# End of the second attention round by token halves: top-eight tiles first, ties on VectorE, sparse products and one whole feed-forward pass per half

### What does this kernel compute?

```python
# block B, src = layernorm(x); b=4, s=512, d=128, 16 heads of 8
dense = softmax(q @ k.T / sqrt(8)) @ v @ out_proj_w.T + out_proj_b
aw = softmax((src @ Qp_w.T + Qp_b) @ (src @ Kp_w.T + Kp_b).T / sqrt(64))
kk = max(1, int(s * 0.2))                       # 102 of 512 are kept in each row
topv, topi = top_k(aw, kk)                      # of equal values the earlier index is kept
sparse = zeros_like(aw).at[bi, si, topi].set(topv)
sparse = sparse / (sum(sparse, -1) + 1e-9) @ (src @ Vp_w.T + Vp_b)
x1 = layernorm(src + sigmoid(lam) * dense + (1 - sigmoid(lam)) * sparse)
ff = relu(x1 @ ff1_w.T + ff1_b) @ ff2_w.T + ff2_b
x = x + layernorm(x1 + ff)
# then x = x + routed_ffn(layernorm(x))         # block F2
```

### Which lines change?

Tiles 0 and 1 are now found by `top`, tiles 2 and 3 by tests (the other way round before). The tests are laid over steps 1 to 35 (to 32 before), the top pieces over steps 4 to 37 (6 to 40 before). The update on GpSimd has one dependent operation fewer for most tests. The tie work leaves GpSimd apart from marking, and VectorE finishes each tile (`keep_bits`). Transposes of tiles 0 and 1 run in step 38, their products, projection, sum and variance in step 39, ahead of the round's last context. Behind the round, `hidden` is split in `into` and `out_of` for each half: half 0 goes through norm and into the feed-forward before the products of tiles 2 and 3. F1 has its halves interleaved too, with 4 matmuls on zeros where 14 were.

```diff
-EARLY, LATE = (0, 1), (2, 3)
-TOP_TILES = LATE
-BIT_TILES = EARLY
+TOP_TILES, BIT_TILES = (0, 1), (2, 3)
+BITS = range(len(BIT_TILES))
 
...
-FIRST_TOP, LAST_TOP = 6, 40
-FIRST_TEST, LAST_TEST = 1, 32
+FIRST_TOP, LAST_TOP = 4, 37
+FIRST_TEST, LAST_TEST = 1, 35
 VALUES_IN, BIAS_IN = 5, 12
 RAMP_WARM = (0, 1, 1, 1, 1, 1)
-WARM = {"start": 14, "first": 4, "step": 2, "end": 3, "context": 2, "norm": 10, "F1": 14, "sparse_qk": 2, "sparse": 10, "L1": 24}
+WARM = {"start": 14, "first": 4, "step": 2, "end": 3, "context": 2, "norm": 10, "F1": 4, "sparse_qk": 2, "sparse": 6, "L1": 24}
 
 
 
...
 
-            out = {1: [("sparse_scores", 1)], VALUES_IN: [("project_v", "B"), ("sparse_v", "B")], BIAS_IN: [("bias", "B")]}
+            out = {1: [("sparse_scores", 0)], VALUES_IN: [("project_v", "B"), ("sparse_v", "B")], BIAS_IN: [("bias", "B")]}
             for n in range(TOP_PIECES):
                 step = FIRST_TOP + n * (LAST_TOP - FIRST_TOP) // TOP_PIECES
                 out.setdefault(step, []).append(("top", n))
             for n in range(TESTS):
-                for b in BIT_TILES:
+                for b in BITS:
                     step = FIRST_TEST + (2 * n + b) * (LAST_TEST - FIRST_TEST) // (2 * TESTS)
                     out.setdefault(step, []).append(("test", (n, b)))
                     out.setdefault(step, []).append(("level", (n, b)))
-            for b in BIT_TILES:
-                for n, name in enumerate(("least", "ties", "last_kept")):
-                    out.setdefault(LAST_TEST + 2 * n + b, []).append((name, b))
-                out.setdefault(LAST_TEST + 6 + b, []).append(("sparse_keep", (b,)))
-            out.setdefault(ROUND_END + 3, []).append(("context_turn", ("B", 0)))
-            out.setdefault(max(TURN_AT), []).append(("sparse_keep", LATE))
+            for b in BITS:
+                out.setdefault(LAST_TEST + b, []).append(("least", b))
+            out.setdefault(LAST_TEST + 2, []).extend([("keep_top", ()), ("keep_bits", 0)])
+            out.setdefault(LAST_TEST + 3, []).extend([("sparse_turn", 0), ("sparse_turn", 1), ("keep_bits", 1)])
+            out.setdefault(ROUND_END + 2, []).extend([
+                ("context_turn", ("B", 0)), ("sparse_out", 0), ("project_out", ("B", 0)), ("add_sparse", 0),
+                ("sparse_out", 1), ("add_sparse", 1), ("variance", ("L1", 0))])
             return out
 
         
...
                     normalise("F1")
-                    piece("turn", "F1")
+                    piece("turn", ("F1", 0))
+                    piece("turn", ("F1", 1))
                     piece("route", "F1")
-                    piece("hidden", "F1")
+                    piece("into", ("F1", 0, range(FT)))
+                    piece("into", ("F1", 1, range(FT // 2)))
+                    piece("out_of", ("F1", 0))
+                    piece("into", ("F1", 1, range(FT // 2, FT)))
+                    piece("out_of", ("F1", 1))
                     for h in range(2):
                         piece("update", ("F1", h))
                         piece("variance", ("B", h))
                     normalise("B")
-            piece("project_out", ("B", 0))
             piece("context_turn", ("B", 1))
-            for i in EARLY:
+            for i in BIT_TILES:
                 piece("sparse_turn", i)
             piece("project_out", ("B", 1))
-            for i in LATE:
-                piece("sparse_turn", i)
-            for h in range(2):
-                for i in tiles_of(h):
-                    piece("sparse_out", i)
-                piece("variance", ("L1", h))
-            normalise("L1")
-            piece("turn", "L1")
-            piece("hidden", "L1")
-            for h in range(2):
-                piece("update", ("L1", h))
-                piece("variance", ("L2", h))
-                piece("normalise", ("L2", h))
-                piece("variance", ("F2", h))
+            piece("normalise", ("L1", 0))
+            piece("turn", ("L1", 0))
+            piece("into", ("L1", 0, range(FT)))
+            for i in BIT_TILES:
+                piece("sparse_out", i)
+                piece("add_sparse", i)
+            piece("variance", ("L1", 1))
+            piece("out_of", ("L1", 0))
+            piece("update", ("L1", 0))
+            piece("normalise", ("L1", 1))
+            piece("turn", ("L1", 1))
+            piece("into", ("L1", 1, range(FT)))
+            piece("out_of", ("L1", 1))
+            piece("variance", ("L2", 0))
+            piece("normalise", ("L2", 0))
+            piece("variance", ("F2", 0))
+            piece("update", ("L1", 1))
+            piece("variance", ("L2", 1))
+            piece("normalise", ("L2", 1))
+            piece("variance", ("F2", 1))
             normalise("F2")
-            piece("turn", "F2")
+            piece("turn", ("F2", 0))
+            piece("turn", ("F2", 1))
...
                 col = slice(b, b + 1)
+                now, then = n % 2 * 2 + b, (n + 1) % 2 * 2 + b
+                if EXP_TESTS < n < TESTS - 1:
+                    pool.wait_ge(sem("cand_ready"), 2 * n + b + 1)
+                    did(pool.tensor_scalar(bits[:, then:then + 1], bits[:, now:now + 1], 0.5, None, ALU.mult))
                 pool.wait_ge(sem("test_done"), 2 * n + b + 1)
                 if n == 0:
                     did(pool.tensor_scalar(normal[:, col], signs[:, col], PASSES, 1 / LIFT, ALU.is_le, ALU.mult))
                     pool.tensor_scalar(cand[:, col], unit[:, col], 2.0 ** 2 ** (EXP_TESTS - 1), None, ALU.mult
                                        ).then_inc(sem("cand_ready"), 1)
-                elif n <= EXP_TESTS:
-                    factor = 2.0 ** 2 ** (EXP_TESTS - n)
-                    did(pool.tensor_scalar(gain[:, col], signs[:, col], PASSES, factor - 1, ALU.is_le, ALU.mult))
-                    did(pool.tensor_scalar(unit[:, col], gain[:, col], 1.0, unit[:, col], ALU.add, ALU.mult))
-                    pool.tensor_scalar(cand[:, col], unit[:, col], factor ** 0.5 if n < EXP_TESTS else 1.5, None, ALU.mult
+                elif n < EXP_TESTS:
+                    up = 2.0 ** 2 ** (EXP_TESTS - n - 1)
+                    did(pool.tensor_scalar(gain[:, col], signs[:, col], PASSES, up - 1 / up, ALU.is_le, ALU.mult))
+                    pool.tensor_scalar(cand[:, col], gain[:, col], 1 / up, cand[:, col], ALU.add, ALU.mult
+                                       ).then_inc(sem("cand_ready"), 1)
+                elif n == EXP_TESTS:
+                    did(pool.tensor_scalar(gain[:, col], signs[:, col], PASSES, 0.25, ALU.is_le, ALU.mult))
+                    did(pool.tensor_scalar(bits[:, then:then + 1], gain[:, col], 0.25, cand[:, col], ALU.add, ALU.mult))
+                    pool.tensor_scalar(cand[:, col], bits[:, then:then + 1], 3.0, None, ALU.mult
                                        ).then_inc(sem("cand_ready"), 1)
                 else:
-                    bit = 2.0 ** (EXP_TESTS - n)
-                    before = unit if n == EXP_TESTS + 1 else level
-                    did(pool.tensor_scalar(gain[:, col], signs[:, col], PASSES, bit, ALU.is_le, ALU.mult))
-                    did(pool.tensor_scalar(level[:, col], gain[:, col], unit[:, col], before[:, col], ALU.mult, ALU.add))
+                    did(pool.tensor_scalar(gain[:, col], signs[:, col], PASSES, 0.5 if n < TESTS - 1 else 1.0,
+                                           ALU.is_le, ALU.subtract))
                     if n < TESTS - 1:
-                        pool.tensor_scalar(cand[:, col], unit[:, col], bit / 2, level[:, col], ALU.mult, ALU.add
+                        pool.tensor_scalar(cand[:, col], gain[:, col], bits[:, now:now + 1], cand[:, col], ALU.mult, ALU.add
                                            ).then_inc(sem("cand_ready"), 1)
                     else:
+                        did(pool.tensor_scalar(level[:, col], gain[:, col], bits[:, now:now + 1], cand[:, col],
+                                               ALU.mult, ALU.add))
                         pool.tensor_scalar(floor[:, col], level[:, col], normal[:, col], None, ALU.mult
                                            ).then_inc(sem("floor_ready"), 1)
...
                                    ).then_inc(sem("tied_ready"), 1)
-
-            pool_ties = Steps(pool, "pool_ties")
-
-            def keep_ties(b):
-
-                pool.wait_ge(sem("ordered"), b + 1)
-                pool_ties.did(pool.tensor_scalar(order[b][:, :], order[b][:, :], ties_left[:, b:b + 1], None, ALU.is_le))
-                pool_ties.wait()
-                pool_ties.did(pool.tensor_tensor(order[b][:, :], order[b][:, :], tied[b][:, :], ALU.mult))
-                pool_ties.wait()
-                pool.tensor_tensor(W[:, BIT_TILES[b], :], W[:, BIT_TILES[b], :], order[b][:, :], ALU.add
-                                   ).then_inc(sem("last_kept"), 1)
 
             def setup():
 
...
+                    turn_half(h, x1n if k == "L1" else xn[k], f"T_{k}", f"xnT_{k}", ready=f"xn_{k}")
```

(213 more changed lines are left out.)

11 lines of the change are left out of this document (4 added, 7 removed).

### What does the profiler show before the change?

How to read it: one execution, slowest core, us unless ns; L and a number is a source line. 1 busy time by engine, 2 the same in 40 slices (tenths; PEclk the granted TensorE clock), 3 DMA queues, 4 the chain that set the end, 5 groups by cost and what they waited for, 6 DMA issues and landing times.

```text
span 244.8 us, 4813 instructions; the slowest of 8 cores (241.3 to 244.8 us)
## 1 busy us (share of the span) xinstructions
PE 230.2 (94%) x1779; PEld 136.1 (56%) x1797; DVE 180.0 (74%) x391; ACT 147.8 (60%) x334; POOL 81.0 (33%) x224
## 2 busy tenths in 40 slices
PE   7999999999988899999899999999999999898975
PEld 2437667667654477523554545555555334777645
DVE  6488787667743578378876999889898964972766
ACT  2413666556658263638898999999998225406012
POOL 4300006000000222203654767676675585020240
PEclk9999999999999999999958999999998559999999
DMA  6920000000000000000000000000000000000000
GB/s 119 227 96 0 3 3 1 3 0 4 0 3 0 3 0 0 0 3 0 3 1 3 0 3 0 3 0 1 4 0 3 1 0 0 3 0 3 0 0 21
DMA packets 1654, 3.13 MB, mean 13 GB/s; under 512 B 352, under 2 KB 1248, under 8 KB 1632
## 3 DMA queue, kind: packets, MB, share of 16 engines
q1 hardware_dynamic: 1632, 2.83, 5.0%
HBM read 2.70 MB, written 0.13 MB: 12 GB/s over the span
## 4 chain that ended last, share of the span: by engine, by line
PE 71%; DVE 10%; ACT 6%; issue 5%; POOL 3%; DMA 2%; POOLq 1%; SPq 0%; DVEq 0%; ACTq 0%
PE low L582 19%; PE sbank L553 15%; PE pv L616 11%; PE sbank L512 7%; ACT junk L827 3%; PE sbank L731 3%; DMA w_first<-in_first 2%; PE pv L599 2%; ACT pT L775 2%; PE pv L602 2%; PE low L658 2%; PE sbank L692 1%; PE low L744 1%; PE low L677 1%; PE low L512 1%
## 5 line engine op out<-in xcount | busy, mean ns | idle before, releaser
L932 DVE TENSOR_REDUCE mpad<-sbank 128x2 f32<-128x1024 f32 x64 | 77.6, 1221 | 23.7 <-PE sbank L553 23.1
L775 ACT ACTIVATE pT<-low 128x512 f32<-128x512 f32 x122 | 66.4, 592 | 39.9 <-PE low L582 38.6
L582 PE MATMUL low<-qp,kx 32*128 32x256 f32 x488 | 87.2, 419 | 0.9 <-ACT pT L775 0.9
L553 PE MATMUL sbank<-kx,qm 32*128 32x512 f32 x256 | 74.1, 648 | 0.3 <-issue 0.3
L582 PEld LDWEIGHTS low<-qp,kx 32*128 32x128 f32 x488 | 57.2, 193 | 10.9 <-ACT pT L775 3.6
L512 PE MATMUL sbank<-warm 128*128 128x512 bf16 x138 | 42.8, 425 | 3.8 <-issue 2.3
L827 ACT ACTIVATE junk<-E,cand 128x512 bf16<-128x512 f32 x62 | 44.5, 723 | 1.6 <-POOL cand L425 1.2
L616 PE MATMUL pv<-pT,vp 128*32 128x256 f32 x512 | 35.8, 400 | 0.7 <-DVE ctxt L909 0.6
L553 PEld LDWEIGHTS sbank<-kx,qm 32*128 32x128 f32 x256 | 21.2, 185 | 21.7 <-issue 18.8
L512 PEld LDWEIGHTS sbank<-warm 128*128 128x128 bf16 x154 | 13.7, 105 | 25.5 <-issue 16.7
L616 PEld LDWEIGHTS pv<-pT,vp 128*32 128x32 f32 x512 | 13.8, 112 | 18.1 <-issue 10.9
(11 more groups left out here) (205 smaller groups left out, 274.9 us busy)
## 6 DMA issues: line engine op xcount, KB each, us to landing
w_B<-in_B SPq DMA_DIRECT2D x1, 896.0 KB, 10.9
row_pack<-in_rows SPq DMA_DIRECT2D x1, 704.0 KB, 8.1
w_A<-in_A SPq DMA_DIRECT2D x1, 576.0 KB, 10.4
x<-in_x SPq DMA_DIRECT2D x2, 128.0 KB, 3.0
w_first<-in_first SPq DMA_DIRECT2D x1, 206.0 KB, 6.0
out<-x_out SPq DMA_DIRECT2D x2, 64.0 KB, 1.6
colp<-in_colp SPq DMA_DIRECT2D x1, 0.5 KB, 11.2
own_at<-in_own_at SPq DMA_DIRECT2D x1, 1.0 KB, 10.2
```

The lines of the kernel that those rows point to most:

```text
L553: last = pe.matmul(sbank[n % 2][:, c, :], qm[g][lines, tokens], kx[K_OF[g]][lines, :], start=True, stop=True)
L582: last = pe.matmul(st_bank(r, item)[:, kt % 2 * HALF:(kt % 2 + 1) * HALF], kx[K_OF[g]][lines, kt * P:(kt + 1) * P], qp[u % 2][lines, :], s ...
L775: act.activation(pT[u % 2][:, j, 2 * a:2 * a + 2, :], st_bank(r, n).rearrange("p (k q) -> p k q", q=HALF), ACT.Exp, scale=SCALE).then_inc( ...
L932: dve.tensor_reduce(lines[:, p % 2 * 2:p % 2 * 2 + 2, ONES_AT[g]], sbank[step % 2][:, :, :], AX.X, ALU.max, negate=True).then_inc(sem("max ...
```

### How long did it take before?

| | before |
|---|---|
| median of 3 runs (lowest to highest) | 246.01 us (245.3 to 246.55) |
| the profiled execution: its own time | 246.68 us |
| span of its slowest core (core 4) | 244.8 us |
| span of its fastest core | 241.3 us |
| mean granted TensorE clock, slowest and fastest core | 0.958 and 0.992 |
| TensorE, VectorE, ScalarE, GpSimd busy | 94%, 74%, 60%, 33% |

### Faster or slower?

The kernel now needs 2.4% less time.

The changed kernel takes 240.25 us (median of 4 runs, 239.23 to 240.46) against 246.19 us, a ratio of 0.9756 (95% interval 0.9716 to 0.9795). The forecast was 240.0 us, with faster as the likeliest case.

The account below looks back on a forecast made before the run. ScalarE was taken to bound up to about 188 us, half-clock TensorE until about 201, and one chain over all tiles behind the last context. Gains of 5.2 + 0.6 + 0.2 = 6.0 us gave 240.0 us, range 236.0 to 244.5.

Parts of the forecast that it names:

- block F1: Block ahead of the round, with its halves now interleaved: some 0.2 us gained.
- The step in the round: Round B: 3 us gained from spreading the tests, most given back by VectorE, 0.6 us gained net.
- thinning the tests: Some 25 ScalarE-bound steps: 62 tests over 34 steps instead of 31 save about 0.12 us each, 3 us.
- given back on VectorE: Tie work in the round: VectorE's added passes return most of the 3 us gained, leaving 0.6 us net.
- its extra passes: VectorE's tie tiles: each gains three passes of 0.74 us and drops one of 0.68, 3.1 us for both.
- the earlier end of the top pieces: VectorE in the round: top pieces end three steps earlier, while tie work starts three later.
- The step in the tail: Chain behind the last context: moved products 1.8, into feed-forward 1.8, out of it 1.6, together 5.2 us removed.
- the products of tiles 0 and 1: Tail: half of the 3.59 us of sparse products now runs before the last context, 1.8 us gained.
- the split by halves: Tail: half of 3.58 us into the feed-forward and the first half's 1.58 out of it leave the chain.
- The path to 248 us: Last tests in half-clock steps; last context slips 7 us, tail at half clock; slower by over 0.5% had chance 0.07.

### Why the time came out as forecast, and which steps did not

The kernel went from 246.19 to 240.25 us, ratio 0.9756, and the forecast was 240.0 us. The total was right, partly by luck: its terms were not, and they cancelled. Three stretches are told apart, and the cores with the full clock give their work: from the start of norm B to the last row maximum of round B; on to the last context; and the tail, on to the sum behind the feed-forward. The first gained 4.7 us, the second lost 3.2, the tail gained 3.5, and block F1 ahead of them gained 0.2 as forecast: 5.2 us in all. The slowest core got 1.3 us more from the clock, since half clock cost it 5.0 us before and 3.7 after. That makes the 6.5 us by which its span fell.

**Main cause.** The gain comes from the threshold search beside round B: tests spread to step 35, and one dependent GpSimd operation fewer behind each. With both put back, and the tail held at the full clock by matmuls on zeros, the kernel took 246.45 us over the runs that its ratio counts (247.25 over all 11), ratio 1.0 (0.996 to 1.0041); with the changed search and the same tail it took 236.49 us, 0.9602. On cores with the full clock the search is worth 3.8 us between the start of norm B and the last row maximum (89.7 to 85.9 us) and 0.4 behind it (25.5 to 25.1); the rest of those 10.0 us goes with the granted clock in the round. With the old search half clock near 122 to 128 us cost four cores 1.5 to 2.0 us each, and at 182 to 200 us it cost five cores 2.4 to 5.7 us; with the new search and a filled tail none did. In four kernels with the new search, 1 of 32 profiled cores fell there.

**The step in the round, 0.6 us net.** I took 3 us from thinning the tests, some 2.4 us given back on VectorE, and did not count the shorter update at all. Measured at the full clock: 4.7 us gained up to the last row maximum, 3.2 us lost behind it. With only the tests put back to steps 1 to 32 the first stretch grew by 1.7 us, not 3; with only the update put back, by 1.2; with both, by 3.8. A likely reading is that VectorE, at 38.3 of 40 us, limits what thinning can bring, and that either form of the old search leaves ScalarE or the wait for GpSimd in the way; no run isolates it. The other 0.9 us was not isolated either; in the traces 0.6 of it lie ahead of the sparse scores, where 4 matmuls on zeros stand ahead of the turns of norm B and 4 between them, instead of 14 ahead. The loss is VectorE's: between the last row maximum and the last context it works 23.01 us in place of 20.25 and is nearly full in both kernels. I put its extra passes at 3.1 us, which is about what this stretch shows, but I set the earlier end of the top pieces against them, and it did not come back in time.

**The step in the tail, 5.2 us.** At the full clock the tail went from 20.2 to 16.7 us, 3.5. I took 1.8 us for the products of tiles 0 and 1, which moved ahead of the last context. With the two halves of the tokens kept together through the feed-forward the tail takes 17.6 us, so this move, with the sums and variance that went along, is left with 2.6 us; it was not put back alone. I took 3.4 us for the split by halves, and it gives 0.9: half 0's way into the feed-forward is not hidden. It stands on TensorE in front of the products of tiles 2 and 3, whose sum ends 8.8 us behind the last context where it ends 4.2 us behind it with the halves together; what half 1 saves later is mostly that delay again. Half 0 does not start at once either. Its variance is ready before the last context ends, but VectorE takes its work in program order, and the dense sum of half 1 stands first, which waits 1.9 us for TensorE (core 3, full clock):

```profile
203.62 0.17 DVE L896 TENSOR_SCALAR vare_L<-mv_L 128x2 f32<-128x2 f32 x1
206.07 0.48 DVE L1160 SCALAR_TENSOR_TENSOR x<-low,sig,xn_B 128x256 f32<-128x256 f32 x1 [1.91 <-PE low L535]
206.47 0.61 DVE L905 SCALAR_TENSOR_TENSOR xn_F<-x,mv_L,row_pack 128x128 f32<-128x128 f32 x2
```

**What no term of the sum held: the clock.** I wrote of half clock in the tail only as part of a slower kernel. It came in the faster one, on 7 of 8 cores: behind the last context TensorE waits for VectorE and ScalarE, is busy 3.1 of 6 us, and half clock follows, which costs the slowest core 3.7 us (20.4 for 16.7). So on that core the shorter tail gave nothing. With 17 matmuls on zeros in those waits and nothing else changed, the kernel took 236.49 us. Against this, the slowest core before lost about 1.5 us at 122 to 130 us and 3.5 at 188 to 201 us. By the Trainium skill ("TensorE: Matmul & The Clock Gate", Part 1) the gate is released by TensorE's own activity; for the tail the runs agree (filled waits, 0.9602 for 0.9756).

**The path to 248 us.** I had named a slower way: the last tests fall into steps at half clock, and the last context slips by 7 us. It did not come, as no core of the changed kernel shows half clock in the round; the last context came 6.7 us earlier on the slowest core.

**Open.** Why TensorE's clock falls in the round with the old search is not shown: the rows ahead of it have TensorE 6.00 of 6 us busy, ends of matmuls being modelled. Shown is only that it goes with the old search: with the tests alone put back 2 of 8 profiled cores fell, with the update alone 3 of 8. Ties on VectorE against ties on GpSimd, the top pieces' new steps, and half 0's norm ahead of the dense sum of half 1 were not tried alone.

### What carries over to other kernels?

Divide both traces at the same few instructions, and do it on a core with the full clock as well as on the slowest: one number per stretch tells work from clock. A reordering that shortens a chain also thins TensorE there; fill its waits in the same edit, or the clock can take the gain back, as it did here with 3.7 us. A half that goes ahead on an in-order engine delays the other half's first step by as much as it takes.

### What was not expected of the hardware?

The later tests and the shorter update, worth 1.7 and 1.2 us of work each alone, were worth 3.8 us of work together and 10.0 us of time, most of the difference being half clock that appeared on some cores and not on others. The eight cores run the same program, but with both put back the spans of one execution went from 238.1 to 243.8 us; with the full clock everywhere they lay within 1.0 us (233.8 to 234.8).
